# Windowed attention and experts in one kernel: softmax two steps and values four steps behind the scores, score rows by key, and the last row sum on VectorE

## The chip, the cores and the metric

One Trainium2 chip; the kernel runs on 8 of its NeuronCores at once, each on its own 2048 tokens, with no traffic between them. A core has TensorE (PE, with its weight loads as PEld), VectorE (DVE), ScalarE (ACT), GpSimd (POOL) and SyncE (SP), which here only issues DMAs. The metric is the device time in microseconds of the slowest core.

## The reference

Tokens are rows of 1024 numbers. Attention looks at a window of 17 keys around each query, in 16 heads of 64, with a learned soft mask; then comes a normalization, a mixture of 8 experts of which each token takes 2, a shared expert, and a second normalization.

```python
q = _ln(silu(x @ Wq).reshape(B, L, H, D), q_g, q_b)
kv = silu(x @ Wkv)
k = _ln(kv[..., :C].reshape(B, L, H, D), k_g, k_b).reshape(B, L, C)
v = kv[..., C:]
wp = silu(x @ Wwin + bwin)
width = sigmoid(wp[..., :H]) * MAX_DIST + 0.5
sharp = sigmoid(wp[..., H:]) * 9.5 + 0.5
scores = stack([einsum('blhd,blhd->blh', q, k_pad[:, w:w + L]) for w in range(17)]) * SCALE
soft_mask = sigmoid((width[..., None] - rel) * sharp[..., None])
attn = softmax(scores - (1.0 - soft_mask) * MASK_PENALTY, axis=-1)
out = sum(attn[..., w][..., None] * v_pad[:, w:w + L] for w in range(17))
x = _layernorm(x + silu(out @ Wout))
# then, on the normalized x: top 2 of 8 experts, softmax of the two router values,
# out = sum of rw * (silu(x Wg) * (x Wu)) Wd  +  (silu(x Sg) * (x Su)) Sd
x = _layernorm(x + out)
```

## The kernel before

Each engine has a program of its own, written out by hand; semaphores are the only order between engines, and on an engine everything runs in the order in which it is written. A DMA issued by SP waits in SP's order too.

The attention runs as a loop over 27 steps. Step s projects queries and keys of two blocks of 128 features (while s < 20; four steps make a unit of 448 tokens), and works on tiles of 112 tokens (19 of them) at fixed lags. `at_tile(s, lag)` is the tile that is `lag` steps old. Before, at step s:

- tile s-4: scores (TensorE, L765: each query against 128 keys, for 16 heads), copied from PSUM by ScalarE into `sw` (L1655, L1656), stored by SP to `scdram`, and read back as `band` (L531): since the 17 keys of query p stand at p to p+16, a row pitch one longer picks them out. The table of key statistics is read into `rkb` (L493). The mask (`penalty_a`, `penalty_b`) is made on GpSimd, with a tanh on ScalarE between. Values of the tile are projected (L679).
- tile s-5: softmax on VectorE (`softmax_a`, then ScalarE's tanh, then `softmax_b`, which has the long reciprocal L1235). SP scatters the weights back to `awdram` (L518) in the same skewed way and loads them as full rows, `wide` (L543).
- tile s-6: TensorE turns `wide` in 16 transposes (L789, `att_turn`), VectorE copies them to `att` (L1191), TensorE multiplies them with the values (L803).
- token tiles of 128, one to two steps later: output projection (L691), residual and normalization (VectorE, with a square on ScalarE and `rstd_x`, `high_part` on GpSimd), turn of the result (L822), router (L836 to L842).

From step 21 on, blocks of the shared expert (L864, L872) are set between as `FILL` says, 24 in all. Their weights `SG`, `SU` are asked for by GpSimd at the end of its step 20. GpSimd also issues 14 DMAs that store expert weights as bf16 (L1946), one a step from step 6.

Behind the loop: the routing tables, the experts' gate and up products (L1004, `xgT`), the down products (L1004, `XT`, `hx`), and a last loop over 16 token tiles. There GpSimd gathers two rows per token (L2038) and adds them (L2055), VectorE adds this to the residual and the shared expert's product (L1562), ScalarE squares, VectorE and GpSimd make the scale (`rstd2`), ScalarE normalizes and SP stores.

## Time and profile before

| | us |
|---|---|
| median of 3 runs (lowest to highest) | 1115.03 (1114.31 to 1117.78) |
| profiled execution, its own time | 1117.56 |
| its span on the slowest core (core 2) | 1115.7 |
| spans of the 8 cores | 1090.7 to 1115.7 |
| TensorE busy on core 2 | 840.7 (75%) |
| VectorE, ScalarE, GpSimd busy | 461.1, 334.1, 295.8 |

The span runs from the first to the last instruction of a core. Busy time is the union of an engine's instructions; the clock that a stretch was granted is given as a share of TensorE's 2.4 GHz. An idle time is put down to what ended it.

### The profile page before, as it was taken

To read this page: it belongs to the slowest core of one execution; us is meant where nothing else is said; L and a number is where in the kernel's file an instruction comes from. 1 tells how busy PE (TensorE), PEld (TensorE's weight loads), DVE (VectorE), ACT (ScalarE), POOL (GpSimd) and SP (SyncE) were. 2 spreads that over 40 slices of the span, in tenths; PEclk is the share of its full clock that TensorE was granted. 3 is DMA by queue.
4 is the path that set the end of the run, shared out by engine and by line. 5 is a ranking of instruction groups with operands and counts; after the bars stand their busy time and mean duration, and the time that the engine had idled before them with its cause. 6 is when DMAs were issued, how large, how long until landed. Compare 5 with 4: busy or idle time off the path is not lost.

```text
span 1115.7 us, 19153 instructions; the slowest of 8 cores (1090.7 to 1115.7 us)
## 1 busy us (share of the span) xinstructions
PE 840.7 (75%) x5706; PEld 449.3 (40%) x5783; DVE 461.1 (41%) x952; ACT 334.1 (30%) x602; POOL 295.8 (27%) x419
## 2 busy tenths in 40 slices
PE   1974877788788667753888998699999939975650
PEld 1542544455445445532444443355555413432210
DVE  1223434655465546553554536233233213423344
ACT  0231324244444433342321231022222213312333
POOL 3011212422222322233111001222222000058885
PEclk9987978789989798876998998899999979988885
DMA  9996886887699779869626137868866889778883
GB/s 164 164 162 128 114 143 95 150 164 167 119 168 168 146 154 144 172 134 207 149 70 176 58 95 292 286 139 140 140 139 213 186 290 323 298 248 261 263 284 132
DMA packets 122099, 196.44 MB, mean 176 GB/s; under 512 B 74996, under 2 KB 84852, under 8 KB 117300
## 3 DMA queue, kind: packets, MB, share of 16 engines
q1 hardware_dynamic: 103412, 123.91, 40.4%
q0 software_dynamic: 18592, 71.31, 35.2%
q8 instruction: 54, 0.88, 0.3%
q14 instruction: 41, 0.34, 0.1%
HBM read 174.14 MB, written 87.38 MB: 234 GB/s over the span
## 4 chain that ended last, share of the span: by engine, by line
PE 45%; DMA 22%; DVE 10%; issue 9%; POOL 8%; ACT 4%; SPq 1%; DVEq 1%; ACTq 0%; POOLq 0%
PE ps L1004 15%; DMA scdram<-sw 7%; PE ps L668 5%; PE ps L679 4%; PE ps L872 4%; PE ps L864 4%; DMA ydram<-yb 4%; PE ps L691 3%; DMA xg<-xbdram,toki 3%; DMA rkb<-ktdram 3%; POOL XT L2055 2%; DVE bden L1235 2%; DMA WK<-Wk 2%; DMA SU<-Su 2%; POOL sil L2005 2%
## 5 line engine op out<-in xcount | busy, mean ns | idle before, releaser
L1004 PE MATMUL ps<-wall,xgT 128*128 x605 | 138.5, 382 | 1.7 <-issue 0.7
L1090 PE MATMUL ps<-SD,hs 128*128 128x512 bf16 x251 | 71.0, 446 | 37.3 <-DVE xs L1555 19.7
L1004 PEld LDWEIGHTS ps<-wall,xgT 128*128 128x128 bf16 x624 | 59.9, 98 | 66.4 <-issue 3.1
L668 PE MATMUL ps<-XT,WQ 128*128 128x448 bf16 (+1 forms) x320 | 70.7, 373 | 16.9 <-DMA WK<-Wk 16.9
L668 PE MATMUL ps<-XT,WK 128*128 128x464 bf16 (+1 forms) x320 | 80.8, 407 | 0.0
L864 PE MATMUL ps<-XT,SG 128*128 128x512 bf16 x245 | 63.7, 404 | 22.3 <-DMA SU<-Su 16.1
L1004 PE MATMUL ps<-wall,XT 128*128 x258 | 63.5, 403 | 21.6 <-ACT yb L1796 13.9
L1527 DVE TENSOR_TENSOR hb<-sil,ps 128x512 bf16<-128x512 f32 x39 | 26.8, 688 | 115.1 <-ACT sil L1778 115.1
L679 PE MATMUL ps<-WV,XT 128*128 128x512 bf16 x286 | 72.3, 399 | 2.7 <-issue 1.6
L2014 POOL DMA_INDIRECT xg<-xbdram,toki x39 | 37.4, 960 | 136.4 <-PE ps L985 111.7
L789 PE MATMUL ps<-sb_ident,wide 112*128 112x112 bf16 (+1 forms) x304 | 25.1, 236 | 59.5 <-DVE att L1191 55.3
L1778 ACT ACTIVATE sil<-ps 128x512 f32<-128x512 f32 x39 | 23.3, 597 | 134.5 <-PE ps L1004 134.5
L872 PE MATMUL ps<-XT,SU 128*128 128x512 bf16 x252 | 62.6, 391 | 1.1 <-DVE lgall L1290 0.5
L1215 DVE TENSOR_TENSOR band<-band,rkb 112x272 f32<-112x272 f32 (+1 forms) x19 | 15.3, 806 | 108.6 <-DMA band<-scdram 57.7
L1090 PEld LDWEIGHTS ps<-SD,hs 128*128 128x128 bf16 x256 | 27.6, 111 | 80.6 <-issue 61.4
L1648 ACT ACTIVATE kr<-ps 128x464 bf16<-128x464 f32 (+1 forms) x40 | 21.0, 526 | 128.1 <-PE ps L668 128.1
L691 PE MATMUL ps<-WO,XT 128*128 128x512 bf16 x243 | 58.3, 379 | 0.7
L1940 POOL TENSOR_SCALAR ust<-ust 128x1 f32<-128x1 f32 x16 | 4.5, 281 | 202.7 <-DVE ust L1269 202.7
L1540 DVE TENSOR_SCALAR yb<-ps,probs 128x512 f32<-128x512 f32 x39 | 29.2, 750 | 68.0 <-DMA ydram<-yb 37.9
L1298 DVE TENSOR_TENSOR hsb<-sil,ps 128x512 bf16<-128x512 f32 x32 | 21.9, 685 | 73.8 <-PE ps L872 70.8
L1702 ACT ACTIVATE sil<-ps 128x512 f32<-128x512 f32 x32 | 19.1, 596 | 104.4 <-PE ps L864 101.6
L1004 PEld LDWEIGHTS ps<-wall,XT 128*128 128x128 bf16 x264 | 27.0, 102 | 57.7 <-issue 34.6
(246 smaller groups left out, 1571.1 us busy)
## 6 DMA issues: line engine op xcount, KB each, us to landing
ydram<-yb SPq DMA_DIRECT2D x39, 512.0 KB, 3.8
scdram<-sw SPq DMA_DIRECT2D x36, 448.0 KB, 11.7
wall<-wgbdram SPq DMA_DIRECT2D x7, 2048.0 KB
xr<-x SPq DMA_DIRECT2D x16, 512.0 KB, 10.2
x1dram<-xr SPq DMA_DIRECT2D x16, 512.0 KB, 7.0
wide<-awdram SPq DMA_DIRECT2D x18, 448.0 KB, 5.4
wgbdram<-Wg POOLq DMA_DIRECT2D x7, 1024.0 KB, 13.9
wgbdram<-Wu POOLq DMA_DIRECT2D x7, 1024.0 KB, 15.7
```

The lines of the kernel that those rows point to most:

```text
L668: ins = pe.matmul(pP[use % 2][:, 0:w], W[:, 1024 * c + 128 * k:1024 * c + 128 * k + 128], xt(k, col, w), start=k == 0, stop=k == 7)
L679: ins = pe.matmul(pP[use % 2][:], xt(k, TQ * i, 128), WV[:, 1024 * k + 512 * gi:1024 * k + 512 * gi + 512], start=k == 0, stop=k == 7)
L691: ins = pe.matmul(pP[use % 2][:], xt(k, 128 * m, 128), WO[:, 1024 * k + 512 * gi:1024 * k + 512 * gi + 512], start=k == 0, stop=k == 7)
L789: ins = pe.transpose(pTb[:, TQ * t:TQ * t + n], wide[i % 2][0:n, 128 * p:128 * p + 128], ident[0:n, 0:n])
L864: ins = pe.matmul(g[:], SG[:, 1024 * f + 128 * c: 1024 * f + 128 * c + 128], xt(c, 512 * tb, 512), start=c == 0, stop=c == 7)
L872: ins = pe.matmul(u[:], SU[:, 1024 * f + 128 * c: 1024 * f + 128 * c + 128], xt(c, 512 * tb, 512), start=c == 0, stop=c == 7)
L1004: ins = pe.matmul(out, lhsT, w.bitcast(BF16), start=first, stop=last)
L1090: ins = pe.matmul(b[z][:], hs[:, TOK * c + 128 * m: TOK * c + 128 * m + 128], SD[:, 1024 * c + 512 * z: 1024 * c + 512 * z + 512], start=c ...
L1527: v.tensor_tensor(hb[t % 2][:], sil[t % 2][:], pairs[t % 2][1][:], ALU.mult).then_inc(v_h, 1)
L1540: v.tensor_scalar(yb[t % 3][:, 512:1024], pairs[(t + 2) % 3][1][:], probs[:, t:t + 1], None, ALU.mult).then_inc(v_y, 1)
L1778: a.activation(sil[t % 2][:], pairs[t % 2][0][:], AF.Silu).then_inc(a_gs, 1)
L2014: q.indirect_dma_start(out=xg[t % 3][:], out_offset=None, in_=xb_dram, in_offset=bass.IndirectOffsetOnAxis(ap=toki[:, t:t + 1], axis=0)).t ...
```

## The change

The lags become 4 for scores (`LS`), 6 for softmax and the projection of values (`LM`), 8 for turned weights and their products (`LA`); the output projection follows at 9 and the turn of the result at 10, and the loop has 29 steps. `FILL` is spread over steps 21 to 28, 24 blocks as before. GpSimd's `penalty_b` runs one step after `penalty_a`. SP loads `wide` one step after its scatter.

The score rows change their layout: `sw` holds, for each key, eight heads side by side, so the band, the mask and the softmax are ordered by half, key and head, and the DMAs move runs of 136 numbers instead of 17. ScalarE's copies write every eighth number, and the transposes read every eighth number of `wide`.

In the last loop GpSimd's sum is gone; VectorE adds the two gathered rows in two passes.

```diff
-NS = 27
+NS = 29
+LS, LM, LA = 4, 6, 8
...
-FILL = {21: (0, 0, 1, 1, 0), 22: (1, 1, 0, 1, 1), 23: (1, 1, 0, 1, 1),
-        24: (1, 1, 0, 1, 1), 25: (1, 1, 1, 1, 1), 26: (1, 1, 1, 1, 1)}
+FILL = {21: (0, 0, 0, 1, 0), 22: (1, 0, 1, 0, 1), 23: (1, 0, 1, 0, 1),
+        24: (1, 0, 1, 0, 1), 25: (1, 0, 1, 0, 1), 26: (1, 0, 1, 0, 1),
+        27: (1, 1, 0, 1, 1), 28: (1, 1, 0, 1, 1)}
...
-    return TOKTILE_AT.get(s - 7)
+    return TOKTILE_AT.get(s - LA - 1)
...
-    return TOKTILE_AT.get(s - 8)
+    return TOKTILE_AT.get(s - LA - 2)
...
                     sp.wait_ge(v_sm, i6 + 1)
-                    sp.dma_start(out=bass.AP(aw_dram[i5 % 3].tensor, 0,
-                                             [[2049, n], [128, NH], [1, K17]]),
-                                 in_=view(prb[i5 % 2], 0, [[K17, NH], [1, K17]], n)
+                    sp.dma_start(out=bass.AP(aw_dram[i6 % 3].tensor, 0,
+                                             [[2056, n], [1024, 2], [1, 8 * K17]]),
+                                 in_=view(prb[i6 % 2], 0,
+                                          [[8 * K17, 2], [1, 8 * K17]], n)
                                  ).then_inc(m_sca, 16)
...
                     ins = pe.transpose(pTb[:, TQ * t:TQ * t + n],
-                                       wide[i % 2][0:n, 128 * p:128 * p + 128],
+                                       view(wide[i % 2], 1024 * w + t, [[8, 128]], n),
                                        ident[0:n, 0:n])
...
-                chain(v.reduce_max(smx[0:n, 0:16], L, AX.X))
+                chain(v.reduce_max(view(smx, 0, [[8, 2], [1, 8]], n),
+                                   by_head(band[i % 2], n), AX.X))
...
-                chain(v.tensor_tensor(L, L, view(rkb[i % 2], 0, [[1, NH], [32, K17]], n),
+                chain(v.tensor_tensor(L, L, view(rkb[i % 2], 0,
+                                                [[8, 2], [32, K17], [1, 8]], n),
                                       ALU.mult))
...
-                a.copy(sw[w][0:n, 0:512], pS[0][0:n, :])
-                a.copy(sw[w][0:n, 512:1024], pS[1][0:n, :]).then_inc(a_S, 1)
+
+                for h in range(2):
+                    ins = a.copy(view(sw[w], 4 * h, [[1, 4], [8, 128]], n),
+                                 view(pS[h], 0, [[128, 4], [1, 128]], n))
+                ins.then_inc(a_S, 1)
...
+                if i5 is not None:
+                    penalty_b(i5)
                 if i4 is not None:
                     penalty_a(i4)
                 if mt is not None:
                     rstd_x(mt)
                     high_part(mt)
-                if i4 is not None:
-                    penalty_b(i4)
...
-                v.wait_ge(g_ys, m + 1)
-                v.scalar_tensor_tensor(X, ybuf(m, 0), 1.0, X, ALU.bypass,
+                v.wait_ge(m_yg[m % 3], 32 * (m // 3 + 1))
+                chain(v.tensor_tensor(X, X, ybuf(m, 0), ALU.add))
+                v.scalar_tensor_tensor(X, ybuf(m, 1), 1.0, X, ALU.bypass,
                                        ALU.add, accum_out=ust2[:, m:m + 1]
                                        ).then_inc(v_u2, 1)
...
-                q.wait_ge(m_yg[m % 3], 32 * (m // 3 + 1))
-                q.tensor_tensor(ybuf(m, 0), ybuf(m, 0), ybuf(m, 1),
-                                ALU.add).then_inc(g_ys, 1)
```

Three places show how the instructions stand. The first is SP's queue in step 13, before: `sw` to `scdram` are the two halves of tile 9's scores, `prb` to `awdram` the weights of tile 8, `wide` their reload.

```order
L507 DMA scdram0<-sw0 112x1024
L507 DMA scdram0<-sw1 112x1024
L518 DMA awdram2<-prb0 112x16x17
L493 DMA rkb1<-ktdram2 112x544
L531 DMA band1<-scdram0 112x16x17
L543 DMA wide0<-awdram2 112x2048
L551 DMA x1dram<-xr1 128x1024
L555 DMA xbdram<-xhi0 128x1024
L480 DMA xr0<-x 128x1024
```

The same step after the change, where the weights scattered are those of tile 7 and the reload is that of tile 6.

```order
L509 DMA wide0<-awdram0 112x2048
L520 DMA scdram0<-sw0 112x1024
L520 DMA scdram0<-sw1 112x1024
L531 DMA awdram1<-prb1 112x2x136
L497 DMA rkb1<-ktdram2 112x544
L547 DMA band1<-scdram0 112x2x136
L556 DMA x1dram<-xr2 128x1024
L560 DMA xbdram<-xhi0 128x1024
L484 DMA xr1<-x 128x1024
```

The reload stands ahead of the scores and no longer behind the scatter of the same tile, and the band's shape is 2 runs of 136 a row instead of 16 of 17.

The second is GpSimd in step 15, before: the store of expert weights, `penalty_a` in four rows, the scale and the rounded copy of a normalized tile, then `penalty_b` in two rows, on the same buffer.

```order
L1946 DMA wgbdram<-Wu 128x4096
L1862 TENSOR_SCALAR shp1<-wpt 112x16
L1864 TENSOR_SCALAR shp1<-wpt 112x16
L1869 TENSOR_TENSOR pen1<-shp1,sb_rel 112x272
L1872 TENSOR_TENSOR pen1<-pen1,shp1 112x272
L1940 TENSOR_SCALAR ust<-ust 128x1
L1941 TENSOR_TENSOR ust<-ust,sb_gb 128x1
L1889 CAST xhi0<-xr0 128x1024
L1879 TENSOR_SCALAR pen1<-pen1 112x272
L1881 TENSOR_TENSOR pen1<-pen1,rkb1 112x272
```

After the change, GpSimd in step 15.

```order
L1964 DMA wgbdram<-Wu 128x4096
L1896 TENSOR_SCALAR pen0<-pen0 112x272
L1898 TENSOR_TENSOR pen0<-pen0,rkb0 112x272
L1879 TENSOR_SCALAR shp1<-wpt 112x16
L1881 TENSOR_SCALAR shp1<-wpt 112x16
L1886 TENSOR_TENSOR pen1<-shp1,sb_rel 112x272
L1889 TENSOR_TENSOR pen1<-pen1,shp1 112x272
L1958 TENSOR_SCALAR ust<-ust 128x1
L1959 TENSOR_TENSOR ust<-ust,sb_gb 128x1
L1907 CAST xhi0<-xr1 128x1024
```

The two rows that read the table moved to the head of the step and to the buffer of the tile before.

The third is VectorE in the last loop, one tile, before: two additions of the shared expert's product, three small rows of the tile ahead, and the residual.

```order
L1552 TENSOR_TENSOR xs2<-xs2,ps4 128x512
L1555 TENSOR_TENSOR xs2<-xs2,ps5 128x512
L1571 TENSOR_SCALAR sil0<-sil0 128x1
L1572 TENSOR_TENSOR sil0<-sil0 128x1
L1574 SCALAR_TENSOR_TENSOR sil0<-sil0 128x1
L1562 SCALAR_TENSOR_TENSOR xs2,sil0<-yb0,xs2 128x1024
```

After the change, VectorE at the same tile.

```order
L1564 TENSOR_TENSOR xs2<-xs2,ps4 128x512
L1567 TENSOR_TENSOR xs2<-xs2,ps5 128x512
L1584 TENSOR_SCALAR sil0<-sil0 128x1
L1585 TENSOR_TENSOR sil0<-sil0 128x1
L1587 SCALAR_TENSOR_TENSOR sil0<-sil0 128x1
L1574 TENSOR_TENSOR xs2<-xs2,yb0 128x1024
L1575 SCALAR_TENSOR_TENSOR xs2,sil0<-yb1,xs2 128x1024
```

One more row of 1024 numbers stands on VectorE for each tile, and one less on GpSimd.

## Rows read from the trace of the kernel before

**Rows 1.** The chain that ended last, share of the span by engine.

```profile
PE 45%; DMA 22%; DVE 10%; issue 9%; POOL 8%; ACT 4%; SPq 1%; DVEq 1%; ACTq 0%; POOLq 0%
```

**Rows 2.** Stretches: start:end, length, busy time of each engine, clock, DMA share, GB/s.

```profile
core 2: us, PE busy (x) PEld busy (x) DVE busy (x) ACT busy (x) POOL busy (x), PEclk, DMA share, GB/s
27.70:58.10 30.40, 27.83 (x233) 17.07 (x232) 7.96 (x18) 7.93 (x19) 0.00 (x0) 1.00 1.06 165
72.00:489.00 417.00, 319.44 (x2640) 190.49 (x2667) 210.85 (x424) 156.00 (x313) 107.05 (x176) 0.85 0.82 146
282.50:306.50 24.00, 20.12 (x183) 12.06 (x186) 12.73 (x23) 10.61 (x20) 6.45 (x10) 0.93 0.80 137
437.50:461.50 24.00, 19.67 (x186) 13.13 (x188) 12.35 (x26) 9.80 (x21) 6.54 (x10) 0.86 0.84 135
527.00:665.00 138.00, 123.42 (x791) 60.82 (x807) 63.06 (x149) 38.89 (x63) 15.82 (x23) 0.95 0.42 107
982.00:1116.00 134.00, 64.99 (x224) 24.75 (x227) 48.03 (x110) 37.65 (x48) 99.48 (x112) 0.77 0.71 234
```

**Rows 3.** Who waited for whom: total us, times, longest us.

```profile
DVE band L1215 <- DMA band<-scdram: 57.7, 10, 9.4
PE ps L789 <- DVE att L1191: 55.3, 17, 7.3
DVE band L1215 <- DMA rkb<-ktdram: 50.9, 5, 17.7
PE ps L765 <- ACT sw L1656: 29.6, 10, 5.7
```

**Rows 4.** Timeline of step 13: start, length, instruction, idle time before it.

```profile
304.58 1.36 DVE L1215 TENSOR_TENSOR band<-band,rkb 112x272 f32<-112x272 f32 x1 [7.50 <-DMA rkb<-ktdram]
...
310.42 1.73 PE L668 MATMUL ps<-XT,WK 128*128 128x464 bf16 x8
315.29 0.91 PE L789 MATMUL ps<-sb_ident,wide 112*128 112x112 bf16 x8 [3.14 <-DVE att L1191]
...
317.71 3.25 PE L668 MATMUL ps<-XT,WK 128*128 128x464 bf16 x8
```

**Rows 5.** The chain in order of time, at steps 4 and 5: start, length.

```profile
73.36 10.93 SPq L507
84.38 10.98 DMA scdram<-sw
```

**Rows 6.** Groups by line and form: busy us, mean ns, idle before.

```profile
L679 PE MATMUL ps<-WV,XT 128*128 128x512 bf16 x286 | 72.3, 399 | 2.7 <-issue 1.6 <-POOL xhi L1889 0.3
L864 PE MATMUL ps<-XT,SG 128*128 128x512 bf16 x245 | 63.7, 404 | 22.3 <-DMA SU<-Su 16.1 <-ACT sil L1702 4.8 <-issue 1.1
L691 PE MATMUL ps<-WO,XT 128*128 128x512 bf16 x243 | 58.3, 379 | 0.7
L789 PE MATMUL ps<-sb_ident,wide 112*128 112x112 bf16 x288 | 24.3, 240 | 58.6 <-DVE att L1191 54.4 <-DMA wide<-awdram 4.1
L803 PE MATMUL ps<-att,vr 128*64 128x112 bf16 x288 | 17.3, 256 | 3.1 <-DVE XT L1197 3.1
```

**Rows 7.** The same view: copies, weight loads, and a strided and a dense product.

```profile
L1655 ACT COPY sw<-ps 112x512 f32<-112x512 f32 x36 | 20.9, 581 | 12.1 <-PE ps L765 5.7 <-DMA scdram<-sw 5.5 <-issue 0.7
L789 PEld LDWEIGHTS ps<-sb_ident,wide 112*128 112x128 bf16 x288 | 19.8, 112 | 68.4 <-issue 65.9
L1215 DVE TENSOR_TENSOR band<-band,rkb 112x272 f32<-112x272 f32 x18 | 14.7, 816 | 108.6 <-DMA band<-scdram 57.7 <-DMA rkb<-ktdram 50.9
L1217 DVE TENSOR_TENSOR band<-band,rqs 112x272 f32<-112x272 f32 x18 | 8.7, 486 | 1.9
```

**Rows 8.** Timeline of the last loop, GpSimd and VectorE.

```profile
1035.41 2.35 POOL L2055 TENSOR_TENSOR XT<-XT 128x1024 f32<-128x1024 f32 x1
1037.87 1.24 DVE L1562 SCALAR_TENSOR_TENSOR xs<-XT,xs 128x1024 f32<-128x1024 f32 x1 [4.60 <-POOL XT L2055]
...
1043.12 2.35 POOL L2055 TENSOR_TENSOR XT<-XT 128x1024 f32<-128x1024 f32 x1
```

**Rows 9.** DMA issues: size of each, median us from issue to landing.

```profile
SU<-Su POOLq DMA_DIRECT2D x4, 512.0 KB, 22.8
```

More of the change, by code:

```diff
@@ L498, in prog_sync @@
             for s in range(NS):
-                i4, i5 = at_tile(s, 4), at_tile(s, 5)
+                i4, i6, i7 = at_tile(s, LS), at_tile(s, LM), at_tile(s, LM + 1)
+                if i7 is not None:
+                    sp.wait_ge(m_sca, 16 * (i7 + 1))
+                    if i7 >= 2:
+                        sp.wait_ge(p_at, 2 * (i7 - 2) + 2)
+                    sp.dma_start(out=wide[i7 % 2][0:nq(i7), :],
+                                 in_=bass.AP(aw_dram[i7 % 3].tensor, 0,
+                                             [[2048, nq(i7)], [1, 2048]])
+                                 ).then_inc(m_wide[i7 % 2], 16)
                 if i4 is not None:
@@ L778, in att_turn @@
                     pe.wait_ge(m_wide[i % 2], 16 * (i // 2 + 1))
-                    mt = turn_of(i + 6 - 1)
-                    prev = [m for m in range(NTT) if last_tile(m) + 8 <= i + 5]
+                    prev = [m for m in range(NTT)
+                            if last_tile(m) + LA + 2 < i + LA]
                     if prev:
@@ L918, in prog_tensor @@
                 fill(s, 1)
-                if i6 is not None:
-                    att_turn(i6, 0)
+                if i8 is not None:
+                    att_turn(i8, 0)
                 if pj:
@@ L924, in prog_tensor @@
                 fill(s, 2)
-                if i6 is not None:
-                    att_turn(i6, 1)
-                    att_values(i6, 0)
+                if i8 is not None:
+                    att_turn(i8, 1)
+                    att_values(i8, 0)
                 if pj:
@@ L931, in prog_tensor @@
                     proj("k", 2 * s + 1)
-                if s == 24:
+                if s == 26:
                     ranks(0)
                 fill(s, 3)
-                if i6 is not None:
-                    att_values(i6, 1)
+                if i8 is not None:
+                    att_values(i8, 1)
                 if pj:
                     stat_q(2 * s + 1)
-                if i4 is not None:
-                    values(i4, 0)
+                if i6 is not None:
+                    values(i6, 0)
                 if s < NAT:
@@ L944, in prog_tensor @@
                     stat_k(2 * s)
-                if i4 is not None:
-                    values(i4, 1)
+                if i6 is not None:
+                    values(i6, 1)
                 if pj:
@@ L1237, in softmax_b @@
                                              ALU.add, ALU.mult))
-                chain(v.reduce_sum(smx[0:n, 16:32], L, AX.X))
+                chain(v.reduce_sum(view(smx, 16, [[8, 2], [1, 8]], n),
+                                   by_head(band[i % 2], n), AX.X))
                 chain(v.reciprocal(smx[0:n, 32:48], smx[0:n, 16:32]))
@@ L1460, in prog_vector @@
                     square("q", 2 * s)
-                if i5 is not None:
-                    softmax_b(i5)
+                if i6 is not None:
+                    softmax_b(i6)
                 if pj:
@@ L1465, in prog_vector @@
                 fill(s, 1)
-                if i6 is not None:
-                    att_turn_out(i6, 0)
+                if i8 is not None:
+                    att_turn_out(i8, 0)
                 if pj:
@@ L1474, in prog_vector @@
                 fill(s, 2)
-                if i6 is not None:
-                    att_turn_out(i6, 1)
+                if i8 is not None:
+                    att_turn_out(i8, 1)
                 if mt is not None:
@@ L1724, in prog_scalar @@
                 fill(s, 0)
-                if i5 is not None:
-                    band_tanh(i5)
+                if i6 is not None:
+                    band_tanh(i6)
                 if i4 is not None:
```

105 lines of the change are left out of this document (49 added, 56 removed).

## The prediction

> **What bounds the kernel now.** I read the chain that ended last first, then the stretches, then the waits inside one step, and last the end of the program. The chain is 45% TensorE and 22% DMA [rows 1]: in places TensorE is not what the program waits for. The stretches say where. Steps 0 to 2 run 30.4 us with TensorE busy 27.8 of them at clock 1.00; from step 4 to step 19 (72 to 489) it is busy 319 of 417 us at clock 0.85 [rows 2]. So 98 us stand idle there, and part of the rest runs at a lowered clock. Within that stretch, steps that do all the work of a tile differ widely: two of them take 24.0 us, but the mean over 16 steps is 26, with less work in the first ones.
>
> The waits name the cause. VectorE's softmax waits 57.7 us for the band and 50.9 us for the key table; TensorE waits 55.3 us for VectorE's copy of the attention weights, which stands behind that softmax in VectorE's order; and 29.6 us in 10 waits for ScalarE's copy of the scores [rows 3]. One step shows the sequence [rows 4]: VectorE begins the softmax of a tile at 304.58 after 7.50 us of waiting for the table that was asked for in the step before; its copy of the turned weights therefore comes late, and TensorE stands still 3.14 us until 315.29. The next eight key matmuls then take 3.25 us, against 1.73 us for the eight that ran ahead of the wait: the same work at half the clock. A late softmax thus costs its wait and some 1.5 us after it.
>
> At the end (982 to 1116) GpSimd is busy 99.48 of 134 us [rows 2] and sets the pace: it adds two gathered rows in 2.35 us once in 7.71 us (1035.41 to 1043.12), and VectorE waits 4.60 us for each sum [rows 8].
>
> **What the change does, part by part.** (1) Scores stay at lag 4; softmax goes from lag 5 to 6, and turned weights and values from 6 to 8. The band and the table asked for in step s are now used in step s+2, so the whole of step s+1 covers the DMA. GpSimd's second penalty part moves to the next step's head, where its table has landed. The reload of the wide rows is asked for a step after its scatter and used one step later again. I count none of the 108 us of VectorE's DMA waits as lasting, and build the new times from steps that had none, not from the sum of waits, since waits overlap.
>
> - Steps 4 and 5: the second tile's scores need the buffer that the first store frees. That store was issued from 73.36 on, took 10.93 us in the queue and 10.98 us to land, at 95.4 [rows 5], while the first weights are still coming in. This stays. A step without values takes 30.4/3 = 10.1 us, so step 5 ends at about 105.
> - Steps 6 and 7 add a tile of values, 72.3/19 = 3.8 us, and its scores, 1: 15 each, to 135.
> - Steps 8 and 9 add the turned weights (24.3/18 = 1.35, their products 17.3/18 = 0.96) and some 1 us of waiting: 18.5 each, to 172. Step 10 adds an output projection, 58.3/16 = 3.6: to 194 [rows 6].
> - Steps 11 to 16 do everything: 6 x 24.0, the two complete steps of rows 2, to 338. Steps 17 and 18 each lack a part, 21.5: to 381. Step 19: to 405.
> - At four unit ends ScalarE computes the reciprocal roots and scores wait: 29.6/10 = 3.0 each [rows 3], 12 in all: step 20 starts at 417, 72 us ahead of 489.
>
> (2) Two more steps at the end. The shared-expert weights are asked for once GpSimd has finished its part of step 20, some 11 us into it, and the last takes 22.8 us [rows 9]: the first filled-in tile can start at 417 + 34 = 451. Before, that was near 527, and from there to the end of the last step (665) TensorE was busy 123.4 of 138 us [rows 2]. All 24 filled-in tiles lie behind this point in both kernels (each near 2 x 63.7/32 = 4.0 us, rows 6). What moved behind it is two tiles of values, two output projections, one turn of weights with its products, and two turns of rows with their router, 35 small matmuls each at the 84 ns of a weight turn's: 7.6 + 7.2 + 2.3 + 5.9 = 23 us. At the same busy share, 123.4/138 = 0.89, the stretch becomes 146/0.89 = 164 us and ends at 615, against 665: **-50 us**. Bounds: with full steps at 26.5 and the last stretch at a share of 0.82 it is -20; with steps at 22.5 and 0.95 it is -70. VectorE, busy 210.85/16 = 13.2 us a step [rows 2], stays below TensorE.
>
> (3) The score rows become key-major with eight heads side by side. The band and scatter DMAs fall from 1792 pieces of 68 and 34 bytes to 224 of 544 and 272. That frees queue time that after (1) hides anyway: 0. In exchange ScalarE's four copies per tile write every eighth element, the 16 weight loads of a tile's turns read every eighth, and two reductions do. No row of before shows these; the nearest is VectorE's product that reads the table 128 bytes apart: 816 ns, against 486 for its neighbour that reads densely [rows 7], 330 ns on 272 elements, 1.2 ns each. That product becomes dense in runs of eight and gives this back, which pays for the reductions. Below, the copies and loads cost nothing (a copy now 581 ns, a load 112). Above, at 1.2 ns an element, a copy gains 0.6 us, of which two lie on the way to the softmax, and 16 loads of 128 columns 2.5: 3.7 us a tile, 70 in all. I take one tenth, **+6**: the 816 also holds contention, since GpSimd reads the same table at that moment, and loads lie under matmuls.
>
> The Trainium skill speaks against this part: Advanced Engine Details and Errata, section SBUF Cachelines, says that accesses which each touch another 16-byte line pay a penalty. The 816 against 486 ns agrees with it in direction; the loads of the turns step exactly 16 bytes, so by the rule all would pay, and with 2.5 us a tile for them the sum would lie near 1091.
>
> (4) The two row sums of the end go to VectorE as two passes. GpSimd keeps 7.71 - 2.35 = 5.36 us a tile. VectorE, now 48.03/16 = 3.0 us a tile [rows 2], pays one more pass of the kind that takes 1.24 [rows 8] and stays near 4.2. What remains is the DMA: 134 us at a share of 0.71 [rows 2] are 95 us of all engines for 16 tiles, 5.95 a tile. Between 5.36 and the 7.71 of now I take 6.3, a little above the DMA's own time. Thirteen tiles gain 1.4, three at the end 1.1: **-21 us** (bounds -33 at 5.4, -12 at 7.0).
>
> The experts between (665 to 982) only shift. Sum: -50 + 6 - 21 = -65 on the profiled execution's 1117.6 (its span of 1115.7 and 1.9 around it), that is 1052.6; it lay 2.5 above the median of 1115.0, so the forecast is **1050 us**.
>
> **The rivals.**
> - The strided reads are dear, 2.5 us a tile for the loads alone: 19 x 2.5 = 47 instead of 6, 1091. For it: the 816 row. Against: a load is 112 ns while a turn's products already take longer than that each.
> - The end keeps its pace, because gathers, not the sum, hold it: 1050 + 21 = 1071. For it: the DMA share of 0.71, with stores and loads beside. Against: VectorE waits for the sum itself [rows 8].
> - The steps don't shorten: the ring ScalarE tanh, VectorE softmax, TensorE turn sets them, not the DMA. Then step 20 stays at 489, the first filled-in tile at 523, the last stretch ends at 687 instead of 665, and the end gives those 22 us back: 1115, no change. For it: even a step with no late softmax waits for VectorE's copy. Against: the two 24.0 us steps.
> - Slower: the turns' weight loads alone. Without part (3) the sum is 1044; 71 us over 19 x 16 = 304 loads are 0.23 us each, so from 0.35 us a load on the kernel is slower than before; at 0.38 it takes about 1125. That is over three times today's 112 ns, and well above the 0.15 more that the table's row would suggest.
>
> **Chances.** Forecast 0.63 (its own range 1022 to 1072), dear strides 0.13, the end unchanged 0.13, steps unchanged 0.06, slower 0.05. A measurement of this kernel tells a change from none at about 0.3%, 3.3 us. Faster 0.91, same 0.03, slower 0.06 (part of the steps' case falls on either side). The range that leaves two in ten out runs from 1014 (steps at 22.5 with the end at 5.4 reach 1018, and free strides 1012) to 1090.
>
> **What would show it.** Right: VectorE's first softmax product starts before the step's first scores with no wait for band or table; step 20 starts near 417; the last step's end near 615; the row sums come every 6.3 us with VectorE no longer waiting for GpSimd. Wrong: copies of scores well over 0.6 us or turns of eight loads over 0.9 us (strides); a wait for VectorE's copy of 3 us and key matmuls at 3.2 us in every step (the ring); gathers that VectorE waits for at 7 us a tile (the end). The forecast fails most easily if a full step is not 24 us once the DMA is gone.

## The result, and the profile after

The changed kernel takes **1102.53 us** (median of 4, 1097.61 to 1112.68) against 1116.4 on the same chip (median of 4, 1114.31 to 1122.79): **0.989** of the time before, 95% interval 0.984 to 0.993. The forecast was 1050, range 1014 to 1090. It is faster, as forecast, but by 14 us instead of 65. Two later comparisons of the same two kernels gave 0.9774 (0.9718 to 0.9829) and 0.9872 (0.9769 to 0.9975). So e8 to e10, and e13 and e14, stand beside a run of the changed kernel on the same chip; the other variants stand beside the kernel before alone. In some executions one half of the chip had a lower clock and took longer: the ratios leave these out, while the times in us are medians of all executions.

The chain that ended last, by engine, answers to [rows 1]. DMA's share fell by one point and VectorE's rose by three.

```profile
PE 44%; DMA 21%; DVE 13%; issue 10%; ACT 6%; POOL 5%; DVEq 1%; ACTq 0%; POOLq 0%; SPq 0%
```

The stretches after, with the columns of [rows 2]: steps 4 to 19, steps 6 and 7 of them, two full steps, all of steps 20 to 28, their later part, and the end.

```profile
core 6: us, PE busy (x) PEld busy (x) DVE busy (x) ACT busy (x) POOL busy (x), PEclk, DMA share, GB/s
72.00:453.00 381.00, 292.79 (x2446) 176.45 (x2469) 193.95 (x387) 172.82 (x296) 96.66 (x168) 0.88 0.72 151
107.00:155.00 48.00, 35.97 (x230) 19.19 (x228) 20.91 (x40) 19.63 (x35) 10.05 (x21) 0.82 0.57 103
277.00:302.00 25.00, 20.29 (x192) 12.41 (x193) 15.37 (x31) 12.34 (x21) 6.99 (x10) 1.00 0.86 221
302.00:327.00 25.00, 21.62 (x190) 12.74 (x191) 14.83 (x31) 12.08 (x21) 6.42 (x10) 0.93 0.75 171
453.00:666.00 213.00, 166.79 (x1115) 86.34 (x1136) 98.91 (x220) 66.31 (x101) 33.31 (x54) 0.87 0.46 116
527.00:666.00 139.00, 118.34 (x771) 60.39 (x785) 63.46 (x154) 37.73 (x59) 10.29 (x17) 0.94 0.29 84
998.00:1102.00 104.00, 51.58 (x188) 20.31 (x192) 63.54 (x126) 37.14 (x48) 66.16 (x90) 0.78 0.82 280
```

Steps 4 to 19 end 36 us earlier than in the slowest core of before, and TensorE still stands idle 381 - 293 = 88 us of them, after 98. Step 20 to the loop's end takes 213 us, TensorE busy for 0.78 of it. As medians over the eight cores, step 20 starts at 452 instead of 478, the loop ends at 663 instead of 653, and the end (from the first square of a row in the last loop) takes 101 us instead of 122. So the 26 us won in the loop's first part are given back with 10 more behind it, and the whole gain is the end's. TensorE's idle time in the whole loop, mean of the cores, is 83.3 + 42.7 = 126.0 us (steps 4 to 19, and the rest), after 87.6 + 35.1 = 122.7. Its busy time in steps 4 to 19 fell from 319.6 to 296.0 us, and in the rest rose from 140.1 to 167.5: what the first part won is nearly all busy time, and rather more came to stand in the second.

Who waited for whom after, with the columns of [rows 3]. VectorE's waits for band and table, 57.7 and 50.9 us before, are no longer in this view. TensorE's wait for the copy of the attention weights fell by 18.5 us, and the one for the copy of the scores rose by 21.

```profile
PE ps L770 <- ACT sw L1670: 50.7, 17, 7.2
PE ps L793 <- DVE att L1195: 36.8, 17, 4.3
DVE lgall L1301 <- PE ps L846: 53.1, 14, 6.6
```

The timeline of one full step (step 14), VectorE and TensorE, answers to [rows 4].

```profile
304.21 0.39 DVE L1171 TENSOR_TENSOR s2q<-sq 128x448 bf16<-128x448 bf16 x1 [1.32 <-ACT sq L1661]
304.52 0.29 DVE L1245 TENSOR_SCALAR bden<-band 112x272 f32<-112x272 f32 x1
...
308.60 0.44 DVE L1254 TENSOR_TENSOR prb<-band,smx 112x272 bf16<-112x272 f32 x1 [0.17 <-DVE smx L1251]
309.26 0.62 DVE L1195 COPY att<-ps 128x896 bf16<-128x896 bf16 x1
...
319.40 0.44 DVE L1238 TENSOR_TENSOR band<-band,smx 112x272 f32<-112x272 f32 x1
326.43 0.17 DVE L1301 COPY lgall<-ps 128x8 f32<-128x8 f32 x1 [6.59 <-PE ps L846]
...
306.38 1.73 PE L673 MATMUL ps<-XT,WK 128*128 128x464 bf16 x8
310.02 0.69 PE L793 MATMUL ps<-sb_ident,wide 112*128 112x112 bf16 x8 [1.92 <-DVE att L1195]
...
311.75 3.18 PE L673 MATMUL ps<-XT,WK 128*128 128x464 bf16 x8
```

No DMA is late here, and TensorE still waits 1.92 us for VectorE's copy, with the next key matmuls at 3.18 us instead of 1.73. VectorE finishes the first half of the next softmax at 319.84, then stands 6.59 us for the router's logits, and only then begins the next step's burst. In this step's burst the second half of the softmax (304.52 to 309.04, 4.5 us) stands ahead of the copy that TensorE needs. In step 13, at a clock of 1.00, the wait was as long (1.90 us), and the next key matmuls kept to 1.73.

A unit's end (step 7 to 9, ScalarE):

```profile
149.43 1.28 ACT L1602 ACT_TABLE_LOAD   x1
152.84 0.26 ACT L1615 ACTIVATE vst<-vst 112x64 f32<-112x64 f32 x1 [2.12 <-POOL vst L1926]
...
155.37 2.00 ACT L1670 COPY sw<-ps 112x512 f32<-112x512 f32 x2 [0.17 <-issue]
...
179.00 1.99 ACT L1670 COPY sw<-ps 112x512 f32<-112x512 f32 x2 [4.77 <-DMA scdram<-sw]
```

The copy at 155.37 stands behind two table loads and a wait for GpSimd, the one at 179.00 behind the landing of the store of step 8; TensorE's scores wait for both.

Groups by line and form, answering to [rows 7]:

```profile
L1670 ACT COPY sw<-ps 112x512 f32<-112x512 f32 x72 | 72.9, 1120 | 25.8 <-DMA scdram<-sw 15.4 <-PE ps L770 9.4 <-issue 0.7
L793 PEld LDWEIGHTS ps<-sb_ident,wide 112*128 112x128 bf16 x288 | 23.7, 156 | 46.1 <-issue 44.1
```

The copies pay 539 ns each (581 before), the loads 44 (112 before). At the end, six of VectorE's sixteen row sums, by line and tile (count, shortest/median/longest ns, first and last start), of before and then of after: 78.6 us from the first to the last, for what took 99.6. At the 7.7 us a tile of before [rows 8] that is a pace of 6.1, forecast 6.3.

```profile
L1562 DVE SCALAR_TENSOR_TENSOR xs<-XT,xs x6: 1226/1241/1244, 992.4 to 1092.0; 128x1024 f32<-128x1024 f32 x6
```

```profile
L1575 DVE SCALAR_TENSOR_TENSOR xs<-XT,xs x6: 1225/1225/1226, 999.5 to 1078.1; 128x1024 f32<-128x1024 f32 x6
```

### The profile page after: what moved, and what is told of

Its sections match the earlier page's. It is cut to its first block, busy times and chain, and to the rows that moved or that the text cites. A ratio compares the mean times of both kernels' runs of the same rounds, so it can differ in the third digit from the quotient of the medians.

```text
span 1101.9 us, 19154 instructions; the slowest of 8 cores (1076.4 to 1101.9 us)
## 1 busy us (share of the span) xinstructions
PE 841.0 (76%) x5705; PEld 452.2 (41%) x5783; DVE 477.0 (43%) x968; ACT 366.5 (33%) x602; POOL 261.7 (24%) x403
## 3 DMA queue, kind: packets, MB, share of 16 engines
q1 hardware_dynamic: 46068, 123.91, 35.1%
## 4 chain that ended last, share of the span: by engine, by line
PE 44%; DMA 21%; DVE 13%; issue 10%; ACT 6%; POOL 5%; DVEq 1%; ACTq 0%; POOLq 0%; SPq 0%
PE ps L1008 12%; PE ps L684 6%; DMA xg<-xbdram,toki 5%; PE ps L696 4%; PE ps L673 4%; DMA ydram<-yb 4%; DMA scdram<-sw 4%; PE ps L876 3%; PE ps L868 3%; DVE bden L1246 3%; DMA SU<-Su 2%; ACT sw L1670 2%; DMA WK<-Wk 2%; DMA XT<-ydram,slots 2%; DMA yb<-ydram,slots 1%
## 5 line engine op out<-in xcount | busy, mean ns | idle before, releaser
L673 PE MATMUL ps<-XT,WQ 128*128 128x448 bf16 (+1 forms) x320 | 75.5, 391 | 15.8 <-DMA WK<-Wk 15.8
L1670 ACT COPY sw<-ps 112x512 f32<-112x512 f32 (+1 forms) x76 | 77.0, 1120 | 27.2 <-DMA scdram<-sw 15.4
L1094 PE MATMUL ps<-SD,hs 128*128 128x512 bf16 x251 | 65.5, 421 | 24.6 <-DVE xs L1567 17.0
L684 PE MATMUL ps<-WV,XT 128*128 128x512 bf16 x286 | 77.1, 419 | 2.9 <-issue 1.5
L673 PE MATMUL ps<-XT,WK 128*128 128x464 bf16 (+1 forms) x320 | 74.8, 385 | 0.0
L1795 ACT ACTIVATE sil<-ps 128x512 f32<-128x512 f32 x39 | 23.3, 597 | 143.4 <-PE ps L1008 143.4
L1661 ACT ACTIVATE vr<-ps 128x512 bf16<-128x512 f32 x38 | 22.7, 597 | 118.6 <-PE ps L684 118.6
L1171 DVE TENSOR_TENSOR s2q<-sq 128x448 bf16<-128x448 bf16 (+1 forms) x40 | 15.7, 393 | 99.4 <-ACT sq L1661 99.4
L770 PE MATMUL ps<-kr,qr 64*112 64x128 bf16 (+1 forms) x304 | 18.5, 247 | 50.7 <-ACT sw L1670 50.7
L793 PE MATMUL ps<-sb_ident,wide 112*128 112x112 bf16 (+1 forms) x304 | 27.7, 242 | 36.9 <-DVE att L1195 36.8
## 6 DMA issues: line engine op xcount, KB each, us to landing
xr<-x SPq DMA_DIRECT2D x16, 512.0 KB, 11.5
```

The costliest lines, as they stand in the source:

```text
L673: ins = pe.matmul(pP[use % 2][:, 0:w], W[:, 1024 * c + 128 * k:1024 * c + 128 * k + 128], xt(k, col, w), start=k == 0, stop=k == 7)
L684: ins = pe.matmul(pP[use % 2][:], xt(k, TQ * i, 128), WV[:, 1024 * k + 512 * gi:1024 * k + 512 * gi + 512], start=k == 0, stop=k == 7)
L1094: ins = pe.matmul(b[z][:], hs[:, TOK * c + 128 * m: TOK * c + 128 * m + 128], SD[:, 1024 * c + 512 * z: 1024 * c + 512 * z + 512], start=c ...
L1661: a.activation(dst, src[:, 0:w], AF.Silu).then_inc(a_P, 1)
L1670: ins = a.copy(view(sw[w], 4 * h, [[1, 4], [8, 128]], n), view(pS[h], 0, [[128, 4], [1, 128]], n))
```

## The experiments

Idle and busy times of TensorE that are given as means over the cores are summed from its rows between the first copy of scores of step 4, that of step 20, and the last logits, and cut at these borders.

**Theory** after the result: TensorE's idle time in the loop is set by the order in which ScalarE, VectorE and GpSimd serve its single PSUM buffers inside a step; the late DMAs only stood in the same places. **Rival 1**: the strided copies and turns took the place of the waits removed. **Rival 2**: TensorE's idle time follows from something that moves from wait to wait whatever the order.

**The strides.** Two variants of the changed kernel, each with one access made dense, so that elements stand at wrong places and the attention is not the reference's; nothing else changes.

```diff
 e1: a.copy(sw[w][0:n, 512 * h:512 * h + 512], pS[h][0:n, :])
 e2: pe.transpose(..., wide[i % 2][0:n, 1024 * w + 128 * t:1024 * w + 128 * t + 128], ...)
```

> The changed kernel with one thing undone: ScalarE copies the scores densely again (592 ns expected instead of 1120); the heads then stand in the wrong order for the band, so this run's attention is not the reference's, but every instruction, size and wait is as in the changed kernel. Theory A (the doubled copies took the place of the DMA waits: TensorE's waits for ScalarE's copies rose from 22.8 to 42.3 us in steps 4 to 19): these waits fall back to near 20 us, and with the softmax earlier and a higher clock the program takes 20 to 30 us less than the changed kernel's 1102, near 1077. Rival B (the lag structure itself, a ring of ScalarE, VectorE and TensorE inside each step, holds a full step at 25 to 26 us): the waits move to VectorE's copies, and the program stays within 8 us of the changed kernel.

> The changed kernel with the 16 turns of a tile reading their weights densely (columns of wide then belong to the wrong heads and keys, so the attention is not the reference's; sizes and waits are unchanged). The changed kernel's loads last 156 ns against 112. Theory A: loads lie under the matmuls and waits, so at most 4 us less than the changed kernel, near 1100. Rival C (the strided weight loads cost what was forecast to be gained): 15 us less or more.

Measured 1107.62 and 1107.44 us, 0.9746 (0.9699 to 0.9794) and 0.9744 (0.9676 to 0.9811) of before on that chip. The copy fell to 589 ns and the load to 113, so both prices are the strides' alone:

```profile
L1670 ACT COPY sw<-ps 112x512 f32<-112x512 f32 x72 | 38.6, 589 | 29.4 <-DMA scdram<-sw 19.2 <-PE ps L770 9.2 <-issue 0.7
```

With dense copies TensorE's idle time in steps 4 to 19 is 76.9 us, against 83.3, and its wait for the copies of scores there 32.7, against 40.3, not near 20; with dense turns the idle time is 85.5. The changed kernel was not run beside them. Its 0.977 to 0.989 elsewhere puts both variants some 3 to 16 us ahead of it, the one that gained no idle time as much as the other, so little of that is likely the strides'. By idle time rival 1 explains 6 us of the 51 that the forecast missed; by the times it could be 16, and the 20 to 30 of e1's theory A are not there.

**The end alone**, in the kernel before: GpSimd's addition is taken out and VectorE makes two.

```diff
-                v.wait_ge(g_ys, m + 1)
-                v.scalar_tensor_tensor(X, ybuf(m, 0), 1.0, X, ALU.bypass,
+                v.wait_ge(m_yg[m % 3], 32 * (m // 3 + 1))
+                chain(v.tensor_tensor(X, X, ybuf(m, 0), ALU.add))
+                v.scalar_tensor_tensor(X, ybuf(m, 1), 1.0, X, ALU.bypass,
...
```

> The kernel before with the last loop alone changed (VectorE adds both gathered rows, GpSimd none). If the end's gain stands by itself: 21 us less than before, near 1095, one tile every 6.3 us or less, and the loop over steps ends as in the kernel before. Then the new lags and layout together are worth nothing or cost some 7 us. If it depends on the earlier part: within 8 us of before.

Measured 1110.97 us against 1133.47, 0.9781 (0.9736 to 0.9826): **-22.5 us** by the end alone. The whole change gave 0.977 to 0.989, so lags, two steps and layout together come to nothing that these intervals can tell from zero.

**The layout.** The changed kernel with the old layout (heads apart, 1792 pieces), and the kernel before with the new one. The first run of the latter (e5) gave no ratio; it was made again as e15.

```diff
 e4, the changed kernel:
-  [[2056, n], [1024, 2], [1, 8 * K17]]
+  [[2049, n], [128, NH], [1, K17]]
...
 e5, e15, the kernel before: the same lines the other way
```

> The new lags and steps and the new end with the old layout: dense copies, dense turns, and 1792 small pieces in each band and scatter DMA as before. Theory A: the lags alone hide these DMAs, TensorE's waits for VectorE's copies stay near the changed kernel's 37 us and those for ScalarE's copies fall to 20 us, so near 1080. Rival B: 1095 to 1105, as the changed kernel. Rival D (the small pieces, not the lags, made the DMAs late): full steps are held by the band again and it takes 1110 or more.

> The kernel before with the new layout alone (scores and weights key-major with eight heads side by side, 224 long pieces a transfer instead of 1792 short ones); lags, 27 steps and the end as before. Theory A (the softmax at lag 5 waits for the band and the table in every step, and the layout shortens just that transfer): 5 to 15 us faster than before, 0.987 to 0.996, with VectorE's waits for the band well below 57 us. Rival B (the layout frees only queue time that was hidden, and ScalarE's copies, 0.54 us dearer each, take it back): 0.997 to 1.008.

> The kernel before with the new layout alone, a second time, since the first comparison was disturbed. Its profile then showed steps 4 to 19 at 403 us against 407 and the last stretch at 172 against 175, so Theory A (the layout is worth something at the old lags) says 0.985 to 0.995 of before; Rival B (what it frees was hidden, and ScalarE's copies take it back) 0.997 to 1.008.

Measured: e4 1118.36 us, 0.9855 (0.9802 to 0.9907). It stands best beside e3, on the same chip, with the same layout and the same end, so that the two differ in lags, steps and what goes with them. There the lags cost **7.4 us** (1116.28 to 1122.92 against 1109.39 to 1115.13), and VectorE's waits for band and table are all but gone, 9.0 us after 113.4 (e3 first):

```profile
L1215 DVE TENSOR_TENSOR band<-band,rkb 112x272 f32<-112x272 f32 x18 | 14.2, 792 | 113.4 <-DMA band<-scdram 62.9 <-DMA rkb<-ktdram 50.5
```

```profile
L1222 DVE TENSOR_TENSOR band<-band,rkb 112x272 f32<-112x272 f32 x18 | 11.2, 620 | 9.0 <-DMA band<-scdram 9.0
```

So the band doesn't hold e4's steps, as its rival D had it, though its time is rival D's (1110 us or more, where before itself took 1133). TensorE's idle time in the loop is 89.3 + 44.7 us in e4, after 90.6 + 37.9 in e3. In steps 4 to 19 (means over the cores) its wait for the copies of weights fell from 38.4 to 21.8 us, but that for the copies of scores rose from 23.6 to 35.6, and that for the first product's copy from 1.4 to 10.7, with dense copies and dense turns.

e15 took 1112.88 us against 1120.09, **0.9939 (0.9902 to 0.9976)**, 7 us faster: its theory A. What VectorE still waits for in e15 (band and table 57.7 and 50.9 before), and how soon the transfers land (size, median us from issue to landing; of before first):

```profile
scdram<-sw SPq DMA_DIRECT2D x36, 448.0 KB, 11.7
rkb<-ktdram SPq DMA_DIRECT2D x18, 238.0 KB, 9.4
awdram<-prb SPq DMA_DIRECT2D x18, 59.5 KB, 10.4
```

```profile
scdram<-sw SPq DMA_DIRECT2D x36, 448.0 KB, 4.9
rkb<-ktdram SPq DMA_DIRECT2D x18, 238.0 KB, 3.9
awdram<-prb SPq DMA_DIRECT2D x18, 59.5 KB, 2.6
```

```profile
L1221 DVE TENSOR_TENSOR band<-band,rkb 112x272 f32<-112x272 f32 x18 | 10.4, 578 | 32.4 <-DMA rkb<-ktdram 28.4 <-DMA band<-scdram 4.0
```

The layout alone takes 76 of the 108.6 us of DMA waits, at the old lags. Steps 4 to 19 become 6 us shorter, TensorE's idle time there 87.0 instead of 87.6: its wait for the copies of weights fell from 37.6 to 26.5 us, and that for the copies of scores, now strided, rose from 23.0 to 35.3. With either cure most of the long DMA waits go, and TensorE stands idle about as long as before.

**The order inside a step.** Two moves in the changed kernel, apart and together, beside the changed kernel itself: the second half of the softmax behind the first, with ScalarE's tanh a step earlier (e8); ScalarE's reciprocal roots from a unit's last step to the middle of the next, with GpSimd's table and SP's store (e9); both (e10).

```diff
 e8 VectorE:      softmax_a(i6)
+                 softmax_b(i6)
                  logits(turn_of(s - 1))
...
 e8 ScalarE:      window_out(s)
+                 band_tanh(at_tile(s + 1, LM))
                  proj_out("v", 2 * i6 + 1)
...
 e9 ScalarE:      proj_out("k", 2 * s)
+                 if s and s % 4 == 0 and projecting(s - 1):
+                     unit_rstd(s // 4 - 1)
...
```

> The changed kernel itself, unaltered, beside its variants on one chip, so that each of them can be set against it. Expected: 0.98 to 0.99 of the kernel before, as in its first comparison (0.9887); on this chip it is the zero for the next three.

> The changed kernel with the second half of the softmax directly behind the first half in VectorE's order, ahead of the router's logits, and ScalarE's tanh of that tile in the step before (between the two halves of values; in steps 21 on at the step's end). Nothing else moves. Theory A (the order inside a step holds it: VectorE waits 6.6 us for the logits, and only then does the 5 us half of the softmax that stands ahead of its copy of the turned weights): TensorE's waits for that copy (19.6 us in steps 4 to 19 and 16.8 behind them, mean of the cores) fall to a third, those for the query copy (5.5) too, and the matmuls at half the clock behind each wait go with them: 25 to 45 us less than the changed kernel. Rival B (the steps are held by what ScalarE copies and by the banks; the softmax only stands in a hole): the waits move to ScalarE's copies of the scores, and the time stays within 6 us of the changed kernel.

> The changed kernel with ScalarE's reciprocal roots of a unit moved from the unit's last step to the middle of the next step, behind its first key copy, with GpSimd's table and SP's store of it. Theory A (at each of five unit ends, ScalarE loads two tables and waits for GpSimd, and the next step's scores wait for their copy behind it, 5 to 6.5 us each): 15 to 30 us less than the changed kernel, and the waits of scores at steps 4, 8, 12, 16, 20 fall to under 1 us. Rival B (those waits come from the store of the scores that must land before the buffer is written again, as at steps 5 and 9): the waits stay, and the time is within 6 us of the changed kernel.

> Both moves together: softmax in one piece ahead of the logits, and the reciprocal roots in the middle of the next step. Theory A (two separate waits that do not cover each other): the gains of the two add up, 40 to 70 us less than the changed kernel, and a full step takes near 24 us. Rival B (both hide the same next limit): the pair gains no more than the better of the two.

Measured: changed kernel 1112.09, e8 1112.13, e9 1097.21, e10 1090.79 us; 0.9774 (0.9718 to 0.9829), 0.9776 (0.9717 to 0.9834), 0.9657 (0.9628 to 0.9686), 0.9600 (0.9559 to 0.9642) of before. The softmax alone gave nothing: theory A of e8 missed, and its rival B is what the trace shows:

```profile
PE ps L770 <- ACT sw L1669: 59.8, 18, 9.6
PE ps L876 <- DVE lgall L1302: 14.8, 3, 5.7
PE ps L826 <- ACT XT L1704: 11.5, 4, 3.5
```

The wait for the weights' copy fell from 36 to 10 us (mean of the cores), but three others took its place: the scores (58.6 us in the loop, from 50.4), the turned rows (11.5 from 1.2), and in the last steps the router's logits, now behind the softmax (14.3 from 0.6). e9 gave 15 us, the low end of its theory A, and the two together 21: more than their sum, but half of what I expected at the least. So the earlier softmax is worth 6 us once e9 stands beside it, and nothing without; that ScalarE is then free at the unit ends is my reading of it. A full step of e10 takes 24.0 us:

```profile
267.00:291.00 24.00, 20.34 (x196) 12.30 (x195) 15.18 (x30) 12.38 (x21) 9.61 (x15) 1.00 1.01 206
291.00:315.00 24.00, 20.56 (x200) 12.50 (x199) 15.54 (x30) 12.53 (x21) 6.99 (x10) 1.00 0.87 184
```

**One copy for both score banks**, in the changed kernel: it reads PSUM in strides and writes densely.

```diff
+  a.copy(sw[w][0:n, :].rearrange("p (c g) -> p c g", g=8),
+         view(both, 0, [[1, 128], [128, 8]], n)).then_inc(a_S, 1)
```

> The changed kernel with one ScalarE copy for both score banks, which reads PSUM in strides and writes densely, instead of two that write every eighth element. Theory A (the doubled copies sit on the way from scores to the next scores): 3 to 8 us less than the changed kernel, 0.97 to 0.975 of before on a chip like the last. Rival B (the step is held by other turns): within 3 us of it. If reading in strides is as dear as writing, the one copy takes 2.0 us or more and nothing changes.

Measured 1105.46 us, 0.9715 (0.9632 to 0.9797): by its middle theory A, but the interval holds the changed kernel's 0.977 too. The copy itself is plain: 1024 elements in 1011 ns, less than half of the 2 x 1120 of the two.

```profile
L1673 ACT COPY sw<-ps 112x1024 f32<-112x1024 f32 x36 | 36.4, 1011 | 30.2 <-DMA scdram<-sw 20.1 <-PE ps L774 9.1 <-issue 0.7
```

**The softmax where VectorE stands idle.** In e11 the whole softmax of the next step's tile comes at the end of VectorE's step, the logits stay first, the roots are late as in e9, and the shared-expert weights are asked for at the head of step 20. e12 has filled-in tiles at other places besides.

```diff
 e11 VectorE:     att_values_out(i8, 1)
+                 softmax_a(at_tile(s + 1, LM))
+                 softmax_b(at_tile(s + 1, LM))
...
 e12:
+FILL = {21: (0, 0, 1, 1, 0), 22: (1, 0, 1, 1, 1), 23: (1, 0, 1, 1, 1),
+        24: (1, 0, 1, 1, 1), 25: (1, 0, 1, 1, 1), 26: (1, 0, 1, 1, 1),
+        27: (0, 0, 0, 0, 1), 28: (0, 0, 0, 0, 1)}
```

> The changed kernel with the whole softmax of the next step's tile at the end of VectorE's step (ahead of the last filled-in tile, so the router's logits stay first in the next step), ScalarE's tanh between the two halves of values, the reciprocal roots in the middle of the next step, and the shared-expert weights asked for at the head of step 20. Theory A (TensorE's idle time in the last nine steps stayed because the softmax now stood ahead of the logits, which TensorE's banks wait for, 14.3 us): those waits go, the last nine steps shorten by 10 to 18 us against 213, and the time is 0.945 to 0.952 of before. Rival B (TensorE's idle time is held by something that moves from wait to wait, some 44 us in the last nine steps whatever the order): 0.957 to 0.963, as with the two moves together.

> The same, and the filled-in tiles at other places: four in each of steps 22 to 26 (ahead of the second scores, between the two turns, between the two products, between the two turns of rows), two in step 21, one each in steps 27 and 28; 24 as before. Theory A (in the last nine steps TensorE waits at fixed hand-overs that nothing covers, 1.8 to 2.0 us before the second product above all): 8 to 15 us less than without the new places. Rival B (the waits move to the next hand-over): within 3 us.

Measured: e11 1078.19 us, 0.9457 (0.9374 to 0.9541), the last nine steps 203 us instead of 211 (medians over the cores), and TensorE no longer waits for the logits or the shared-expert weights: theory A by the ratio, though two us short of the ten expected there. e12 1078.94: rival B there. Its steps 27 and 28, left with one filled-in tile each, wait 8.4 and 7.0 us for GpSimd's high part in its slowest core, which itself stands behind VectorE, after 1.8 us each in e11. e11 had made a new wait: GpSimd stands 21 us at the second penalty part of a unit's first tile, whose table now comes late, and VectorE's row norm, ahead of TensorE's second product, stands behind it.

```profile
453.88 1.25 POOL L1894 TENSOR_SCALAR pen<-pen 112x272 f32<-112x272 f32 x1
476.28 0.76 POOL L1896 TENSOR_TENSOR pen<-pen,rkb 112x272 f32<-112x272 f32 x1 [21.15 <-DMA rkb<-ktdram]
```

```profile
480.51 0.81 DVE L1287 TENSOR_SCALAR xr<-xr,ust 128x1024 f32<-128x1024 f32 x1 [11.65 <-POOL ust L1957]
```

**The waits left.** e13 puts that penalty part behind GpSimd's rows' part; e14 adds the one copy of e6 and puts the row norm behind the first product's copy; e16 is the changed kernel again.

```diff
 e13 GpSimd:
-                if i5 is not None:
+                if i5 is not None and i5 % 4:
                     penalty_b(i5)
...
                     high_part(mt)
+                if i5 is not None and i5 % 4 == 0:
+                    penalty_b(i5)
 e14 VectorE, beside the copy of e6:
-                    norm_x2(mt)
                     att_values_out(i8, 0)
+                    norm_x2(mt)
```

> The kernel with the softmax at the end of VectorE's step, late reciprocal roots and early shared-expert weights, and besides it GpSimd's second penalty part of each unit's first tile behind its rows' part instead of at the step's head. Theory A (GpSimd stands 21 us at that part while the key table's transfer is out, VectorE's row norm waits for GpSimd, and TensorE's second product waits 9.5 and 8.4 us for VectorE at steps 20 and 21, 4.5 at a unit's first step): these waits go, 15 to 25 us less than without it, 0.925 to 0.933 of before. Rival B (VectorE's copy waits for something else there, such as the weights' transfers): within 3 us of 0.946.

> The same, with one copy of the scores for both banks (reads in strides, writes densely) and VectorE's row norm behind its copy of the first product. Theory A (what is left in a full step, 0.73 us before the second scores and 1.2 before the second product, and 2.0 in the last steps, is those two hand-overs): 10 to 25 us less than without the two, a full step near 23 us. Rival B (the next hand-over takes it): within 4 us.

> The changed kernel itself, the zero for this chip: 0.977 to 0.989 of before.

Measured: changed kernel 1105.95 us, e13 **1056.18** (0.9435, 0.9369 to 0.9502), e14 **1040.76** (0.9300, 0.9235 to 0.9364). By its ratio to before e13 looks like rival B, but the changed kernel's ratio is 0.9872 on this chip and was 0.9774 on e11's. Set against these, e13 is 0.956 and e11 0.968 of the changed kernel: some 13 us between them, short of theory A, and the two never ran beside each other. In the trace the wait at step 21 is gone; that of 9.1 us at step 20 stays, where the eight requests for shared-expert weights stand ahead of GpSimd's rows' part. e14 gains 15 us more, theory A. Its steps 4 to 19, two full steps, and the last nine:

```profile
66.00:413.00 347.00, 279.95 (x2449) 170.11 (x2470) 196.85 (x390) 142.69 (x264) 97.44 (x165) 0.92 0.87 170
249.00:272.00 23.00, 20.34 (x190) 12.29 (x192) 16.13 (x32) 10.33 (x18) 7.01 (x9) 1.00 0.83 165
272.00:295.00 23.00, 20.48 (x190) 12.06 (x192) 13.93 (x29) 10.44 (x18) 6.74 (x10) 1.00 1.00 213
413.00:608.00 195.00, 162.77 (x1114) 84.72 (x1135) 96.67 (x216) 63.41 (x101) 38.08 (x64) 0.93 0.48 125
```

Over the cores, step 20 starts at 405 and the loop ends at 599, where the forecast had 417 and 615. Lags, tiles and DMAs are the changed kernel's; the two copies became one, and otherwise only the order of work on engines and queues differs. TensorE's idle time in the loop is 58.5 + 29.6 = 88.1 us instead of 126.0, and its busy time 280.6 + 163.9 instead of 296.0 + 167.5, at a clock of 0.92 and 0.93 instead of 0.88 and 0.87. So rival 2 falls, though e8 looked like it.

## Why the prediction was wrong

The sum was -50 + 6 - 21; over the cores it came to about +10, with the strides in it, and -21.

1. *DMA waits gone*: right in the trace, and no gain by itself (e4 beside e3: 7.4 us slower). I took VectorE's waits for band and table as what made its copies late, and so left TensorE idle. They ended late copies only because they came last. With them gone, the 4.5 us of the softmax's second half still stand ahead of those copies, and ahead of that the logits, for which VectorE now waits 53.1 us. "The steps don't shorten: the ring sets them" was a rival at 0.06 and came nearest: over the cores, steps 4 to 19 lost 24 us of busy time, about the 23 us of work that I had moved behind step 20 in the sum, and only 4 us of idle time. Its ring is not the whole of it, as e8 mends that order and gains nothing alone; e9 to e14 show that several orders hold the step together.
2. *The step that failed most: step 20 at 417*, built from steps that had no wait. Core 6 reached it at 453. Steps 4 and 5: forecast 33, measured 35. Steps 6 and 7: forecast 30, measured 48; I added busy times at full clock (10.1 for projections), but the stretch ran at 0.82, after waits of 3.11 and 2.56 us for VectorE's copy of normed queries (below), and 4 us of a unit end's wait fall into it. Steps 8 to 19: forecast 282, measured 298. Two quiet steps of before at 24.0 were taken as what every step takes without DMA waits; they take 25.0 after, and 24.0 and 23 only with the orders changed. The four unit ends cost TensorE 6.49, 4.49, 5.12 and 6.05 us of waiting for copies of scores, not 3.0 each, and the landing of step 8's store, which the sum left out, another 5.24 in step 9.

The first of these two waits, in the timeline of step 6 (TensorE): the key matmuls behind it run at 3.25 us for eight.

```profile
112.21 1.73 PE L673 MATMUL ps<-XT,WK 128*128 128x464 bf16 x8
117.04 0.53 PE L720 MATMUL ps<-sq,mb 128*128 128x448 bf16 x1 [3.11 <-DVE qr L1187]
...
118.27 3.25 PE L673 MATMUL ps<-XT,WK 128*128 128x464 bf16 x8
```

3. *The last stretch*: forecast 198 us from step 20 on, measured 213, at a busy share of 0.78 instead of the 0.89 taken from 527 on. In each of steps 20 to 25, softmax and turned weights now meet without projections to cover them: waits for the copies of weights and of the first product are 26.4 us from step 20 to the loop's end, after 13.6 (means over the cores).
4. *Strides*: the copies paid nearly the upper bound I had worked out (0.54 of 0.6 us), not a tenth; the loads paid 0.044 us, a third of the bound taken from the product's row. And the layout as a whole is worth 7 us gained at the old lags, not +6 lost, with transfers that land sooner: the term's sign was wrong. At the new lags no run tells (e4 0.9855, the changed kernel 0.977 to 0.989). The 1.2 ns an element came from a mean that four of the 18 products raise: these took 1346 to 1366 ns, each beside GpSimd's product on the same table. In e4, without such long ones, the strided product takes 620 ns, and in the changed kernel the dense one 430: 0.7 ns an element.
5. *The end*: -21 forecast, -21 measured over the cores and -22.5 alone, and by the mechanism named: from 998 on VectorE no longer waits for GpSimd's sums (70.5 us before), but 31 us for the gathers.

The Trainium skill, Advanced Engine Details and Errata, section SBUF Cachelines, says an access pattern that touches another 16-byte line with each element is slower. The copies agree in direction: 1120 ns at steps of 32 bytes against 589 dense. So do the loads at steps of 16 bytes, 156 against 113, but that is 0.7 us a tile of 16, far below the 2.5 that I had put on that rule.

What stays open: how much of the four waits of 5.6 to 8.1 us for scores that e14 still has in steps 5 to 10 is the landing of the stores of scores, for which ScalarE waits 21.9 us in it; a third score buffer was not tried. Open too is what each move of e11 to e14 is worth by itself: e11 moves the softmax and the requests for weights at once, e14 the copy and the row norm.

## What to carry to other kernels

When a long wait ends a stall, look at what the waiting engine still has to do before it serves the bound engine: here that work, not the wait, was what remained when the wait was gone. Price a step by the order on each engine as it will stand, not by the quiet steps seen. A move that gives nothing by itself (e8) may give something beside another (e10, 6 us more than e9), so try them together before dropping one. And take the work that a change moves elsewhere out of what a stretch seems to win.

## What the hardware showed unexpectedly

- ScalarE's copy of 512 f32 elements from PSUM takes 589 ns written densely and 1120 ns written at steps of 32 bytes; one copy of 1024 elements that reads PSUM at steps of 512 bytes and writes densely takes 1011 ns. In these copies the strided writing paid, and the strided reading did not.
- VectorE's reductions of 272 f32 elements took 641 ns reading at steps of 32 bytes, against 436 densely. Its product with the table took 620 ns reading the table at steps of 128 bytes (e4) and 430 in runs of eight (the changed kernel). Beside GpSimd's product on the same table four of 18 took 1346 to 1366 ns before, and four 1030 to 1037 in e15; one more such pair in e15 took 441, so what makes them long stays open.
- 224 long pieces instead of 1792 short ones (e15) brought the scatter's landing from 10.4 to 2.6 us, and that of the untouched store of scores from 11.7 to 4.9.
